# Issuing six of a half's thirteen band loads from GpSimd in the even step instead of ScalarE in the odd one

### Which function is being tuned?

```python
def _csa(x, w_qkv, w_v, w_proj):          # K = 3, K2 = 9, HEADS = 4, C = 128
    att = jnp.einsum('bhwc,oc->bhwo', x, w_qkv)
    att = att.reshape(B, N, HEADS, K2, K2).transpose(0, 2, 1, 3, 4)
    att = jax.nn.softmax(att * scale, axis=-1)
    patches = ...                         # the 3x3 neighbours of each pixel
    v = jnp.einsum('pij,bnpj->bnpi', w_v, patches)
    out = jnp.einsum('bhnpq,bhnqd->bhnpd', att, v)
    ...                                   # each of the 9 outputs is added at its place (fold)
    return jnp.einsum('bhwc,oc->bhwo', y, w_proj)
x = x + _csa(_gn(x), ...)
x = x + _L1_conv_ref(_gn(x), ...)         # a binarised 3x3 convolution
```

### What was edited?

The six loads of the odd-numbered bands (j = 1, 3, ..., 11) leave ScalarE's odd step. GpSimd issues them in its even step, one step earlier by the count, behind its copies of the row ends and before its addition to `acc_sum`. It first waits until the half is free (`y_done`) and the scratch is written (`s_wa`); once the pipeline is full these waits stand before its product `x1_sq`. The loads count on a semaphore of their own, `s_rp`, on which the first band matmul of a half waits too.

```diff
+                s_rp = [sem(f"band_by_pool{k}", c) for k in range(2)]
...
-                                pe.wait_ge(s_ra[slot // 2], 16 * JT * (it + 1))
+                                pe.wait_ge(s_ra[slot // 2], 16 * (JT + 1) // 2 * (it + 1))
+                                pe.wait_ge(s_rp[slot // 2], 16 * (JT // 2) * (it + 1))
...
                     @block.scalar
-                        def load_bands(i, u, cut):
-                            slot, it = place(i, u, -2)
-                            half = slot // 2
-                            act.wait_ge(s_wa[half], 16 * (it + 1))
-                            av = a_d[half].rearrange("(j t) (q c) -> j q t c", j=JT, q=K2)
-                            for j in range(1, JT, 2)[cut]:
-                                act.dma_start(band[K2 * j:K2 * (j + 1), half, :, j:j + 3, :].rearrange("q t m c -> q t (m c)"),
-                                             av[j]).then_inc(s_ra[half], 16)
...
-                            if u % 2 == 1 and valid(i, u, -2):
-                                after(act, y_done, least(i, s - 4))
-                                load_bands(i, u, slice(0, 4))
...
-                            if u % 2 == 1 and valid(i, u, -2):
-                                load_bands(i, u, slice(4, 6))
...
                     @block.gpsimd
+                        def load_bands(i, u):
+                            slot, it = place(i, u, -1)
+                            half = slot // 2
+                            av = a_d[half].rearrange("(j t) (q c) -> j q t c", j=JT, q=K2)
+                            for j in range(1, JT, 2):
+                                pool.dma_start(band[K2 * j:K2 * (j + 1), half, :, j:j + 3, :].rearrange("q t m c -> q t (m c)"),
+                                               av[j]).then_inc(s_rp[half], 16)
...
                             if valid(i, u, -6):
                                 slot, it = place(i, u, -6)
                                 img = it // IPI
+                                if u % 2 == 0 and valid(i, u, -1):
+                                    pool.wait_ge(y_done, least(i, s - 4))
+                                    pool.wait_ge(s_wa[place(i, u, -1)[0] // 2], 16 * (place(i, u, -1)[1] + 1))
                                 pool.wait_ge(x1_done, s - 5)
...
                                 pool.tensor_copy(rows[:, :, :, W + TILES + 1:XW], rows[:, :, :, TILES:2 * TILES - 1]).then_inc(ends_done, 1)
+                            if u % 2 == 0 and valid(i, u, -1):
+                                if not valid(i, u, -6):
+                                    after(pool, y_done, least(i, s - 4))
+                                    slot, it = place(i, u, -1)
+                                    pool.wait_ge(s_wa[slot // 2], 16 * (it + 1))
+                                load_bands(i, u)
                             if valid(i, u, -6):
                                 pool.tensor_tensor(sum_p, sum_p, x1p, ALU.add).then_inc(sq_done, 1)
```

### Where does the old version spend its time?

One profiled execution on the slowest core, in us unless ns is written; L12 is line 12 of the kernel. 1 busy time (PEld: TensorE's weight loads), 2 busy tenths in 40 slices (PEclk: granted clock), 3 DMA queues, 4 the chain that ended last, 5 costly groups with the idle time before them and its releaser, 6 DMA issues. The chain is left out here.

```text
span 3045.4 us, 158543 instructions
## 1 busy us (share of the span) xinstructions
PE 2741.9 (90%) x64857; PEld 2486.8 (82%) x64857; DVE 2281.3 (75%) x3787; ACT 1503.3 (49%) x2220; POOL 1716.2 (56%) x2324
## 2 busy tenths in 40 slices
PE   7969999998999998999999899999898999959999
PEld 3368888887888888888888788888888888849998
DVE  8967777776777776777777677777777777738888
ACT  3445555554555555555555455555554555513332
POOL 2046666766776666666667666766666666720000
PEclk9979999999999999999999999999999999979999
DMA  6647777777787777777777777777777777737777
GB/s 230 230 123 227 220 222 220 226 221 215 211 230 223 222 222 213 209 225 218 217 214 228 199 226 224 226 212 220 211 215 211 217 223 216 225 102 218 220 220 199
DMA packets 629672, 650.84 MB, mean 214 GB/s; under 512 B 46560, under 2 KB 461220, under 8 KB 625064
## 3 DMA queue, kind: packets, MB, share of 16 engines
q1 hardware_dynamic: 483496, 569.16, 63.2%
q10 hardware_dynamic: 145664, 73.41, 9.8%
HBM read 188.34 MB, written 152.06 MB: 112 GB/s over the span
## 5 line engine op out<-in xcount | busy, mean ns | idle before, releaser
L764 ACT ACTIVATE v_s<-ps_v 128x768 f16<-128x768 f32 x768 | 621.5, 809 | 861.6 <-PE ps_v L662 853.6
L849 DVE TENSOR_TENSOR v_s<-ps_v,v_s 128x768 f16<-128x768 f32 x768 | 734.5, 956 | 413.6 <-ACT v_s L764 396.5
L696 PE MATMUL ps_y<-band,vt 117*64 117x45 f16 (+1 forms) x40960 | 877.6, 205 | 137.6 <-issue 110.6
L696 PEld LDWEIGHTS ps_y<-band,vt 117*64 117x64 f16 x40960 | 812.3, 117 | 205.7 <-issue 126.9
L662 PE MATMUL ps_v<-wv_h,xn 128*128 128x128 f16 x9216 | 924.7, 222 | 32.9 <-issue 22.3
L905 POOL TENSOR_TENSOR an<-e,ri 128x648 f32<-128x648 f32 x256 | 483.6, 1889 | 653.7 <-issue 337.5
L662 PE MATMUL ps_v<-wv_l,xn 128*128 128x128 f16 x4608 | 830.5, 222 | 9.3 <-issue 9.2
L662 PEld LDWEIGHTS ps_v<-wv_h,xn 128*128 128x128 f16 x9216 | 747.3, 99 | 64.9 <-issue 27.1
L662 PEld LDWEIGHTS ps_v<-wv_l,xn 128*128 128x128 f16 x4608 | 457.5, 99 | 39.7 <-issue 17.6
L918 POOL TENSOR_TENSOR a_s<-an,a_s 128x648 f16<-128x648 f32 x256 | 375.9, 1468 | 92.5 <-ACT a_s L797 90.4
L672 PE MATMUL ps_l<-wq_h,xn 128*128 128x324 f16 x1024 | 305.1, 310 | 30.4 <-issue 15.1
(11 more groups left out here) (199 smaller groups left out, 3051.2 us busy)
## 6 DMA issues: line engine op xcount, KB each, us to landing
vt<-v_s SPq DMA_DIRECT2D x1024, 234.0 KB
a_scratch<-a_s SPq DMA_DIRECT2D x128, 648.0 KB, 6.0
vt<-v_s SPq DMA_DIRECT2D x256, 216.0 KB
band<-a_scratch SPq DMA_DIRECT2D x896, 50.6 KB
band<-a_scratch ACTq DMA_DIRECT2D x768, 50.6 KB
xc<-in_x SPq DMA_DIRECT2D x32, 1024.0 KB, 4.8
x_in<-in_x SPq DMA_DIRECT2D x256, 128.0 KB, 4.3
x_scratch<-x_s ACTq DMA_DIRECT2D x256, 128.0 KB, 4.2
```

The lines of the kernel that those rows point to most:

```text
L696: last = pe.matmul(o[:, col:col + hi - lo, r:r + 3], vt[0:KT, slot // 2, t, row, 64 * h:64 * h + 64], win[:, h, l, lo:hi, :], start=tile = ...
L764: act.activation(vp[:, :, :, 0, :], ps_v[(u + g) % 2][:, 0:768].rearrange("p (q h d) -> p q h d", q=3, d=HD), ACT.Copy).then_inc(vhi_done, 1)
L849: dve.tensor_tensor(vp[:, :, :, 1, :], ps_v[(u + g) % 2][:, 0:768].rearrange("p (q h d) -> p q h d", q=3, d=HD), vp[:, :, :, 0, :], ALU.su ...
```

### What were the times without the change?

| what | value |
|---|---|
| time, three runs | 3059.39 us median (3043.42 to 3063.01) |
| the profiled execution: own time, span | 3047.23 us, 3045.4 us |
| TensorE matmul busy | 2741.9 us, 90% |
| VectorE busy | 2281.3 us, 75% |
| GpSimd busy | 1716.2 us, 56% |
| ScalarE busy | 1503.3 us, 49% |
| mean granted TensorE clock | 0.972 |
| band matmuls, first and last start | 210.1 and 2700.4 us, 128 halves |
| TensorE's band matmuls waiting for the band load | 25.7 us, 23 times |
| GpSimd busy between 1200 and 1500 us | 196.51 us |
| TensorE busy between 1200 and 1500 us | 275.24 us |

### What happened to the run time?

Run time went up by 2.5%.

The changed kernel took 3125.61 us (median of 4 runs, 3112.55 to 3130.43) against 3055.18 us before in the runs compared with it: ratio 1.0252, 95% interval 1.0213 to 1.0292. It is slower by about 70 us. They are not formed from the two medians, which give 1.0231 here; elsewhere too the two can differ by up to 0.2%.) The profiled execution has a span of 3127.6 us against 3045.4. Nearly all of the difference lies in the pass that the change touches: its band matmuls now run from 210.0 to 2777.4 us, 20.06 us per half instead of 19.45, which is 77 us over 128 halves.

A forecast was written before the change was run, and what follows sets the result against it. TensorE was taken as the bound, its band matmuls at 19.45 us per half. A loss of 128 to 230 us, less 40 us of gain and with slack elsewhere, was taken as 105 us: 3165 us, range 3045 to 3330 us.

The forecast's parts named there:

- Earlier by the count was not earlier in time: At GpSimd's even step: it reaches the new loads at about 1506.45, when ScalarE already issues them (1505.88); only ScalarE's last two come sooner.
- The 136 us: At the band matmuls: idle 110.6 us under "issue" and 25.7 us under the band load, the most earlier loads could give.
- this gain: At the band loads: ScalarE's last two would come sooner, worth 40 us at most.
- ScalarE's relief: On ScalarE, which loses the six loads: it had spare time, so relief is worth nothing.
- The path of the loss: GpSimd's odd step: normalisation about 4.1 us late, row-end copies near 1519.3, value product stalls 1.8 us.
- The price of a load: GpSimd's issue of each load: guessed 0.9 us, between 0.45 and 1.4, making 5.4 us per half.
- the loop of two GpSimd steps: On GpSimd: two steps of 7.5 us plus 5.4 us of issue make 20.4 us against 19.45, 1.0 us more.
- The slack: GpSimd's odd step: row-end copies end at 1515.2, TensorE wants them at 1517.53; taken as 2.3 us, beside 1.26 us idle.
- The other side of the prediction: GpSimd's issue at about 0.5 us per load fits its slack, loads land sooner: about 3015 us; faster by over 1%, chance 0.13.

### Why was the prediction right, and where its sum was not?

**The main cause.** The loss of 2.5% comes from issuing the loads on GpSimd, in two parts. First, each load holds GpSimd 0.57 us, 3.43 us per half and 440 us in all, and its copies of the row ends then reach TensorE late: that wait grew from 7.0 to 78.2 us. Plain products of the same length at the same place, with no load moved, cost 0.9% (3072.32 us, ratio 1.0092, interval 1.0060 to 1.0124). Second, loads of many pieces on GpSimd's queue disturb the rest. With GpSimd's other work cut so that the row-end wait shrank to 10.6 us, the new issue still cost 1.2% over the same cut with the old issue (3083.29 against 3048.38 us). Six small loads of 90 pieces on GpSimd, with the real bands left to ScalarE and SyncE, cost 2.9%, and of 9 pieces 1.4% (3130.58 and 3084.13 us). The mean time of a 576-byte band packet on SyncE's queue was 40.1 ns before, 40.2 with plain products and 47.2 in the changed kernel. That the pieces are the second part of the change's own loss is carried over from the small loads; no run moved the real bands in fewer pieces.

**Earlier by the count was not earlier in time: right.** The prediction read from the timeline that GpSimd reaches its even step's end when ScalarE already issues in the odd step. Measured between 700 and 1600 us, the last of the six loads was issued on average 4.2 us behind SyncE's first of the same half, against 3.3 us before. The 136 us that the band matmuls had waited, for transfers or for nothing visible, became 132 us. Of the 40 us that the prediction allowed at most for this gain, 4 us came.

**ScalarE's relief is worth nothing: not refuted, not isolated.** Its busy time fell by 23 us and the kernel became slower. A run in which ScalarE issued all six loads at one later place lost 0.7% (ratio 1.0073), so where ScalarE issues does matter.

**The path of the loss: right for the first part.** The prediction named late normalisation, late copies of the row ends in the odd step and a value product that waits for them. TensorE waited 78.2 us in 93 places for these copies, and 61.6 us of that, 63 times, was for those of the odd step. The prediction let each of the 128 halves pay 1.0 to 1.8 us; 63 of them did, with 1.0 us on average.

**The price of a load: mis-sized.** The prediction guessed 0.9 us between bounds of 0.45 and 1.4; the trace has 0.57. Put into its own sum, 3.4 us per half delay the normalisation by 2.2 us (3.43 - 1.26), inside the 2.3 us of slack that it read from one window, and the loop of two GpSimd steps becomes 15.0 + 3.4 = 18.4 us, under the 19.45 us of a half. By that sum nothing would have been lost. The forecast of 105 us came near the measured 70 by luck: this price was too high by more than a half, the slack was taken too large, and a part of the loss had no term.

**The slack: read from one place.** The 2.3 us between the end of the row-end copies and the value product that needs them belonged to one odd step. Over 119 odd steps of the trace before, this distance has a median of 1.1 us, and in 86% of them it is under the 2.2 us of delay. The even steps had little more, a median of 1.2 us, and in the same window TensorE even stood for them:

```profile
1506.55 0.23 PE L662 MATMUL ps_v<-wv_h,xn 128*128 128x128 f16 x1 [0.24 <-POOL xn L936]
```

The run with plain products shows what a delay of this size costs: 76 us of row-end waits, but 0.9% of time, about 28 us, while the waits at the bands shrank from 136 to 120 us. A sum of waits would have given too much here.

**The part that was missing.** The prediction had no term for what loads issued by GpSimd do to the others. It isn't the bytes: small loads of 1.4 KB cost at least as much. It is at most in small part TensorE's wait for them: without it the small loads cost 2.9%, with it 3.6%, and the intervals overlap. It isn't lateness: ScalarE's loads, issued 5.0 us behind SyncE's first, left band waits of 115 us. It goes with the pieces: 90 against 9 made 1.0293 against 1.0136. With the pieces the other queues' band packets grew longer: beside small loads of 90 pieces they took 42.4 ns on SyncE's queue and 45.7 ns on ScalarE's, beside those of 9 pieces 39.6 and 39.7 ns, and 40.1 and 40.0 ns before. The six loads themselves took more DMA time as well: 6.5% of 16 engines' span after, 3253 us, against about 2820 us before (ScalarE's queue fell from 9.8% of 3045.4 us to 3.9% of 3127.6 us). Why a packet takes longer beside GpSimd's is not shown.

Where this part is paid can be read from two profiled executions, the changed kernel's and that with plain products, 43.9 us apart. TensorE waited 12.2 us longer at the bands (131.9 against 119.7 us), 8.5 us longer for ScalarE's `carry` (12.1 against 3.6 us) and 2.6 us longer for the row ends, and its own matmul time was 18.4 us longer (2757.7 against 2739.3 us), with the mean granted clock at 0.965 against 0.972. Before, it was 2741.9 us at 0.972. Whether the lower clock is cause or result of the standstills stays open. With GpSimd's other work cut, the remaining 1.2% was not at the bands (164.8 against 161.3 us); where it stood is mostly not shown.

**The other side of the prediction.** It said that at 0.5 us per load the issue would fit into the slack and the kernel would come out at 3015 us. The price was nearly that, 0.57 us, and the kernel took 3125.61 us: both of its conditions beyond the price failed. The slack of 2.3 us was 1.1 us by the median, and the loads were issued later, not sooner.

The Trainium skill, page "DMA: Bandwidth & Descriptors", section "SWDGE vs HWDGE vs iDMA", says that GpSimd's cores compute the descriptors of the DMAs issued there in software, and that GpSimd's and the hardware's descriptors feed different queues inside a DMA engine, between which it goes round. The trace agrees on the first: the loads appear as q0 software_dynamic and as 570 ns of busy GpSimd each; for the second the traces show only the separate queue, not how an engine divides itself. The same section warns that VectorE's two-port mode can lock GpSimd out while it writes descriptors; no sign of it is in this trace, where minimum and median of 768 issues are both 570 ns and the longest took 763 ns.

### What carries over to other kernels?

A load issued by GpSimd is work of that engine: here 0.57 us each, whatever its bytes, so count it against the slack of the copies that another engine waits for, and take that slack over many steps, not from one that may be roomy. A step earlier by the loop's count means nothing until both engines' timelines are laid side by side. If GpSimd issues loads at all, try to give it few pieces: small loads of 9 cost half of what those of 90 did. And price a change by a stand-in of equal length first: plain products and small loads separated here what the rows of waits alone had not separated.

### What was not expected of the hardware?

- The issue time on GpSimd hardly depends on the load: 570 ns for 90 pieces of 576 bytes, 570 for 90 pieces of 16 bytes, 518 for 9 pieces of 16 bytes. The time to landing neither: medians 3.5, 3.4 and 3.0 us.
- Small loads that only GpSimd waits for slowed the kernel by 2.9% with 90 pieces, though they took 1.3% of the DMA engines' span and the whole band traffic had stayed on its old queues. The band packets on those queues took 42.4 and 45.7 ns on average, against 40.1 and 40.0 before.
- With 75.6 us of waits for the row ends on the limiting engine, where 7.0 us had been, the kernel lost only about 28 us.
